# Attention scores formed twice, from parts brought back through HBM; slots with six buffers

## The chip, the cores and the metric

One of the eight cores of a Trainium2 chip runs the whole program. The metric is the time on the device in microseconds of one execution.

## The reference

A decoder of two layers on 16 sequences of 128 tokens with 256 features, all in float32. Each of six sublayers is added to its input and normalised:

```python
x = _layernorm(x + _L0_attn_ref(x, ...))      # 16 heads of 16, causal
x = _layernorm(x + _L0_xattn_ref(x, ctx_512, itok, ...))   # 8 experts, dense, weighted by gates
x = _layernorm(x + _L0_ffn_ref(x, ...))       # attention with scaled scores and a gate, then routing, one expert a token
x = _layernorm(x + _L1_attn_ref(x, ...))      # rotary attention
x = _layernorm(x + _L1_xattn_ref(x, ctx_512, ctx_512, ...)) # cross attention
x = _layernorm(x + _L1_ffn_ref(x, ...))       # 8 experts, 6 of them a token, and a shared one
```

Attention is the same each time: `softmax(q k^T / 4) v` over 128 queries and 128 keys, for 16 heads.

## The kernel before

The program is a row of blocks, one after another: attention stage CAUSAL, `experts0`, attention stage SCALED, `routing`, `slots`, attention stages ROTARY and CROSS, `experts1`. All engines meet between blocks. An attention stage goes over 16 tiles (one sequence of 128 tokens each). The code of every engine is written out step by step by hand; in one step the engines work at up to four tiles at once: p (projection), a (scores, one tile behind), c (weighted values), l (output and normalisation). Semaphores carry the order; each engine works strictly in the order of its own code, and so does a queue of transfers.

For one tile TensorE transposes x, makes q and k (QK) and v, transposes the high and low parts of k (`kparts`) and of q (`qhigh`, `qlow`), and multiplies four heads at a time against a block-diagonal `kdiag` (the function `scores`, queries on partitions). VectorE finds the row maxima, ScalarE takes the exponential head by head with the maximum as bias (`softmax_numerators`), TensorE transposes the result (`probs_to_keys`, 16 transposes), VectorE copies it to `probsT`, and TensorE weighs v with it (`weighted_values`, L538) into `OTB`, which ScalarE copies to `oT` (L597). SyncE loads x and stores the result, and after four loads issues what a later block needs (`prefetch`). In SCALED, GpSimd first fills the table `routed` in HBM and splits the biases of the slots.

`slots` goes over 23 groups of 128 routed rows with four buffers, in a loop of the hardware (`Fori`), an expert's two products with a normalisation, a GELU and two more normalisations.

## Time and profile before

| | us |
|---|---|
| median of 3 runs | 1725.94 (1720.92 to 1726.95) |
| the profiled execution, its own time | 1720.96 |
| its span in the trace | 1719.1 |
| TensorE busy | 1495.5, 87% |
| VectorE, ScalarE, GpSimd busy | 1192.0, 786.6, 420.0 |
| mean granted TensorE clock | 0.941 |

The span runs from the first to the last instruction of the profiled execution, its own time is some 2 us longer. Matmuls overlap in the pipeline and their ends are modelled, so that the distance from start to start says more about TensorE than its busy time.

### The profile page before, as it was taken

How to read it: one execution, taken by the hardware profiler on the slowest of the kernel's cores; microseconds unless marked ns; L12 is line 12 of the kernel's file. 1: busy time of each engine (PE TensorE's matmuls, PEld its weight loads, DVE VectorE, ACT ScalarE, POOL GpSimd, SP SyncE). 2: the span in 40 equal slices, each digit the busy share in tenths (PEclk: the TensorE clock that was granted, in tenths of full speed). 3: DMA queues.
4: the chain of work that ended last, by engine and by line, in shares of the span. 5: the costliest groups of instructions: out<-in, count | busy, mean ns of one | idle time of the engine just before them, and what ended most of it. 6: DMA issues, size and time to landing. Idle time of an engine off the chain costs nothing. (4 is left out here: it accounts for less than half of the span.)

```text
span 1719.1 us, 32058 instructions
## 1 busy us (share of the span) xinstructions
PE 1495.5 (87%) x9738; PEld 1121.9 (65%) x9761; DVE 1192.0 (69%) x2551; ACT 786.6 (46%) x2075; POOL 420.0 (24%) x522
## 2 busy tenths in 40 slices
PE   6999979999999849999745888599997999779997
PEld 4666669998899726666542444366664677468886
DVE  4888854555454728888622777599995999757777
ACT  4676621222222127777412433477764777523332
POOL 2121131111020022232214777222111222160000
PEclk9999989999999969999857999799997999879999
DMA  5200030001000163000033221000003001010000
GB/s 171 87 23 20 16 105 25 25 12 37 12 25 0 37 256 124 19 18 18 13 134 101 57 61 44 16 20 18 24 16 122 24 31 31 18 35 1 26 13 25
DMA packets 52524, 79.97 MB, mean 47 GB/s; under 512 B 9044, under 2 KB 41813, under 8 KB 51676
## 3 DMA queue, kind: packets, MB, share of 16 engines
q1 hardware_dynamic: 48476, 66.51, 11.8%
q0 software_dynamic: 3968, 12.48, 1.9%
q8 instruction: 40, 0.66, 0.2%
q14 instruction: 40, 0.33, 0.1%
HBM read 53.93 MB, written 25.95 MB: 46 GB/s over the span
## 5 line engine op out<-in xcount | busy, mean ns | idle before, releaser
L549 ACT ACTIVATE probs<-bank,negmax 128x128 f32<-128x128 f32 x1024 | 288.3, 385 | 81.1 <-DVE negmax L707 74.9
L747 POOL TENSOR_TENSOR qlow<-qk,qhigh 128x512 fp32r<-128x512 f32 x64 | 85.1, 1330 | 531.9 <-ACT qhigh L593 531.9
L943 ACT ACTIVATE hid_high<-bank 128x512 fp32r<-128x512 f32 x128 | 76.5, 598 | 273.9 <-PE bank L897 273.9
L707 DVE TENSOR_REDUCE negmax<-bank 128x4 f32<-128x512 f32 x256 | 171.9, 685 | 33.5 <-PE bank L523 32.2
L973 DVE SCALAR_TENSOR_TENSOR hid_low<-bank,hid_high 128x512 fp32r<-128x512 f32 x128 | 87.5, 689 | 141.1 <-ACT hid_high L943 138.8
L703 DVE COPY probsT<-bank 128x512 f32<-128x512 f32 x256 | 169.4, 684 | 14.5 <-PE bank L423 12.7
L423 PE MATMUL bank<-ident,probs 128*128 128x128 f32 x1024 | 150.3, 280 | 0.0
L911 PE MATMUL bank<-wb_high,hid_high 128*128 128x256 f32 x512 | 144.3, 282 | 0.0
L913 PE MATMUL bank<-wb_high,hid_low 128*128 128x256 f32 x512 | 144.2, 282 | 0.0
L912 PE MATMUL bank<-wb_low,hid_high 128*128 128x256 f32 x512 | 144.1, 281 | 0.0
L522 PE MATMUL bank<-kdiag,qhT 128*128 128x512 f32 x256 | 131.5, 514 | 3.0 <-ACT probs L549 2.4
L423 PEld LDWEIGHTS bank<-ident,probs 128*128 128x128 f32 x1024 | 111.5, 141 | 25.4 <-issue 21.0
L538 PE MATMUL bank<-probsT,v 128*32 128x128 f32 x2048 | 99.4, 283 | 3.2 <-DVE probsT L703 1.2
L538 PEld LDWEIGHTS bank<-probsT,v 128*32 128x32 f32 x2048 | 43.1, 108 | 90.0 <-issue 63.6
L523 PE MATMUL bank<-kdiag,qlT 128*128 128x512 f32 x256 | 101.5, 397 | 0.0
L895 PE MATMUL bank<-xT_high,wa_high 128*128 128x512 f32 x256 | 101.2, 395 | 0.0
L896 PE MATMUL bank<-xT_low,wa_high 128*128 128x512 f32 x256 | 101.0, 395 | 0.0
L897 PE MATMUL bank<-xT_high,wa_low 128*128 128x512 f32 x256 | 101.0, 395 | 0.0
L477 PE MATMUL bank<-wqkv,xT 128*128 128x512 f32 x192 | 96.5, 627 | 2.8 <-ACT xT L573 2.8
L912 PEld LDWEIGHTS bank<-wb_low,hid_high 128*128 128x128 f32 x512 | 96.5, 188 | 1.3
L911 PEld LDWEIGHTS bank<-wb_high,hid_high 128*128 128x128 f32 x512 | 96.4, 188 | 1.3
L913 PEld LDWEIGHTS bank<-wb_high,hid_low 128*128 128x128 f32 x512 | 96.4, 188 | 0.0
(266 smaller groups left out, 3433.3 us busy)
## 6 DMA issues: line engine op xcount, KB each, us to landing
x_dram<-xo SPq DMA_DIRECT2D x48, 128.0 KB, 1.7
x<-x_dram SPq DMA_DIRECT2D x48, 128.0 KB, 2.0
routed_dram<-fill POOLq DMA_DIRECT2D x1, 5934.0 KB, 19.0
t_row<-routed_dram SPq DMA_DIRECT2D x23, 258.0 KB
w_raw<-in_wa SPq DMA_DIRECT2D x8, 512.0 KB, 3.5
w_raw<-in_wb SPq DMA_DIRECT2D x8, 512.0 KB, 3.5
wa<-in_wa SPq DMA_DIRECT2D x1, 4096.0 KB, 12.2
wb<-in_wb SPq DMA_DIRECT2D x1, 4096.0 KB, 23.3
```

The lines of the kernel that those rows point to most:

```text
L423: ins = pe.transpose(dst[:, k * P:(k + 1) * P], src_of(k), ident[:])
L522: pe.matmul(s[:], qhT[:, g, :], kdiag[:, g], start=stage != CAUSAL, stop=False)
L523: pe.matmul(s[:], qlT[:, g, :], kdiag[:, g], start=False, stop=True).then_inc(s_made, 1)
L538: ins = pe.matmul(OTB[HP * r:HP * (r + 1), g * P:(g + 1) * P], v[c.p][:, HG * g + r, :], probsT[g % 2][:, r, :], start=True, stop=True, sk ...
L549: ins = act.activation(probs[g][:, r, :], SB[g % 2][:, r * P:(r + 1) * P], ACT.Exp, bias=negmax[:, g, r:r + 1])
L703: dve.tensor_copy(probsT[g % 2][:].rearrange("p r q -> p (r q)"), PTB[g % 2][:]).then_inc(probsT_kept, 1)
L707: dve.tensor_reduce(negmax[:, g, :], SB[g % 2][:].rearrange("p (r k) -> p r k", r=HG), AX.X, ALU.max, negate=True).then_inc(max_kept, 1)
L895: pe.matmul(z[:], wah[u][:, k, w], xTh[:, k, cols(g)], start=k == 0, stop=False)
L896: pe.matmul(z[:], wah[u][:, k, w], xTl[:, k, cols(g)], start=False, stop=False)
L911: pe.matmul(o, hidh[i % 2][:, c, w], wbh[u][:, c, :], start=c == 0, stop=False)
L912: pe.matmul(o, hidh[i % 2][:, c, w], wbl[u][:, c, :], start=False, stop=False)
L913: ins = pe.matmul(o, hidl[i % 2][:, c, w], wbh[u][:, c, :], start=False, stop=c == HC - 1)
```

## The change

Each attention stage now makes the scores twice, once with queries on partitions (for the maxima alone) and once with keys on partitions, so that the exponential comes out as the weighted values need it. q and k of all heads lie in one array `raw`; TensorE transposes it (four transposes), ScalarE keeps the high part and VectorE the low part. SyncE stores the parts in five transfers to an HBM buffer (`put_parts`), and they are brought back by four transfers for each kind of scores (`forms`), each to 48 partitions, 16 dimensions of a head times 3 parts, 1 KB a run: a plain array, and one in which the other operand stands block-diagonally for two heads. Those for the scores by query (`q_plain`, `k_diag`) are issued by SyncE, those for the scores by key (`k_plain`, `q_diag`) by ScalarE, at the end of its step and a step later. The maxima are transposed, split and put into two more rows of `q_diag` by four small transfers (`put_max`), against rows of ones in `k_plain`, so that the exponential needs no bias and takes 512 columns at once.

A step now spans six tiles, and a stage 21 steps; the loops are written out. There are 4 buffers for v, 5 for xb. GpSimd makes `raw` in ROTARY. The fill of `routed` and the split of the biases stand in CAUSAL in place of SCALED. Prefetches are issued by ScalarE, two a step from the fourth step on; `wb` is loaded in `routing`. `slots` has six buffers, no hardware loop, and the second product (c) stands two tiles behind the first (a) in place of one.

```diff
+SLOT_BUFFERS = 6
...
+        parts = [dram(f"parts_dram_{i}", [P, 3, 2 * D]) for i in range(2)]
...
-            probsT = [sb(f"probsT_{i}", [P, HG, P]) for i in range(2)]
...
+            qpl, kpl = ([sb(f"{n}_plain_{i}", [P, 4, D], F32R) for i in range(2)] for n in ("q", "k"))
+            qdi, kdi = ([sb(f"{n}_diag_{i}", [P, 2, 4, D], F32R) for i in range(2)] for n in ("q", "k"))
...
+            def part_rows(i, which, j):
+
+                return parts[i].rearrange("(q j d) s n -> j (d s) q n", q=4, j=2)[j][:, :, which * D:(which + 1) * D]
+
+            def forms(queue, a, made, plain, diag, which, done):
+
+                i = a.p
+                queue.wait_ge(parts_out[i], 80 * (a.u + 1))
+                if a.b >= 2:
+                    queue.wait_ge(made, 4 * a.n - 4)
+                for j in range(2):
+                    rows = slice(64 * j, 64 * j + 48)
+                    queue.dma_start(plain[i][rows].bitcast(F32), part_rows(i, which, j)).then_inc(done[i], 16)
+                    queue.dma_start(diag[i][rows, j].bitcast(F32), part_rows(i, 1 - which, j)).then_inc(done[i], 16)

...
+                def put_parts(a):
+
+                    i = a.p
+                    if a.b >= 2:
+                        sp.wait_ge(s_form[i], 64 * a.u)
+                        sp.wait_ge(t_form[i], 64 * a.u)
+                    high, low = qkh[i][:].bitcast(F32), qkl[i][:].bitcast(F32)
+                    sp.wait_ge(hi_kept, a.n + 1)
+                    sp.dma_start(parts[i][:, 0, :], high).then_inc(parts_out[i], 16)
+                    sp.dma_start(parts[i][:, 2, 0:D], high[:, 0:D]).then_inc(parts_out[i], 16)
+                    sp.dma_start(parts[i][:, 1, D:2 * D], high[:, D:2 * D]).then_inc(parts_out[i], 16)
+                    sp.wait_ge(lo_kept, a.n + 1)
+                    sp.dma_start(parts[i][:, 1, 0:D], low[:, 0:D]).then_inc(parts_out[i], 16)
+                    sp.dma_start(parts[i][:, 2, D:2 * D], low[:, D:2 * D]).then_inc(parts_out[i], 16)
+
+                def put_max(a):
+
+                    i = a.p
+                    sp.wait_ge(mTh_kept, a.n + 1)
+                    sp.wait_ge(mTl_kept, a.n + 1)
+                    for j in range(2):
+                        for k, m in enumerate((mTh, mTl)):
+                            row = 64 * j + 48 + k
+                            sp.dma_start(qdi[i][row:row + 1, j].rearrange("a q (b n) -> a (q b) n", b=2).bitcast(F32),
+                                         m[i][8 * j:8 * j + 8].bitcast(F32)).then_inc(m_put[i], 16)
+
...
+                for s in range(STEPS):
+                    a1, a2, a5 = at(s - 1), at(s - 2), at(s - 5)
+                    if a1:
+                        put_parts(a1)
+                    if s >= 1 and at(s + 1):
+                        load(at(s + 1))
+                    if a1:
+                        forms(sp, a1, s_made, qpl, kdi, 0, s_form)
+                    if a2:
+                        put_max(a2)
+                    if a5:
+                        store(a5)
...
+                def pair_products(to, g, plain, diag, mask, inc):
+                    beta, up = g // 2, g % 2
+                    for v_ in range(2):
+                        q = 2 * up + v_
+                        n = slice(beta * P, (beta + 1) * P)
+                        o = to[:, v_ * D:(v_ + 1) * D]
+                        if stage == CAUSAL:
+                            pe.matmul(o, identb[:], mask[:, 0:2, :], start=True, stop=False)
+                        ins = pe.matmul(o, plain[:, q, n], diag[:, :, q, n], start=stage != CAUSAL, stop=True)
+                    ins.then_inc(inc, 1)
+
...
+                def scores_by_key(c, g):
+                    if g == 0:
+                        pe.wait_ge(t_form[c.p], 64 * (c.u + 1))
+                        pe.wait_ge(m_put[c.p], 64 * (c.u + 1))
+                    wait(pe, pT_kept, 4 * c.n + g - 1)
+                    pair_products(PT[g % 2], g, kpl[c.p], qdi[c.p], maskk, st_made)
...
+                def numerators(c, g):
+                    act.wait_ge(st_made, 4 * c.n + g + 1)
+                    wait(act, av_made, 4 * c.n + g - 3)
+                    act.activation(pT[g][:].rearrange("p r q -> p (r q)"), PT[g % 2][:], ACT.Exp, scale=float(DK) ** -0.5).then_inc(pT_kept, 1)
...
+                        forms(act, a, st_made, kpl, qdi, 1, t_form)
+                    if s >= 3:
+                        for to, what in later[:2]:
+                            act.dma_start(to, what).then_inc(big_loaded, 16)
+                        later = later[2:]
+                for to, what in later:
+                    act.dma_start(to, what).then_inc(big_loaded, 16)
+                prefetched[0] += 16 * len(prefetch)
+                wait(act, big_loaded, prefetched[0])
...
+                    dve.memset(kdi[i][:].bitcast(F32).rearrange("p j q n -> p (j q n)"), 0.0).then_inc(cleared, 1)
+                    dve.memset(qdi[i][:].bitcast(F32).rearrange("p j q n -> p (j q n)"), 0.0).then_inc(cleared, 1)
...
-                dve.memset(kdiag[:].bitcast(F32).rearrange("p g r k -> p (g r k)"), 0.0).then_inc(kdiag_cleared, 1)
...
                     sp.dma_start(rows[:, :, D:2 * D], x2.rearrange("b p n -> p b n")).then_inc(row_loaded, 16)
+                    sp.dma_start(wb[:], t["wb1"]).then_inc(wb_loaded, 16)
+                    sp.wait_ge(wb_loaded, 16)
...
-                    return (n, n % 4, n // 4) if 0 <= n < SLOTS else None
-
-                for n in range(3):
-                    step(*(s(n - back) for back in range(4)))
-                with eng.Fori(0, (SLOTS - 3) // 4) as j:
-                    for u in range(3, 7):
-                        step(*((j * 4 + (u - back), (u - back) % 4, j + (u - back) // 4) for back in range(4)))
-                for n in range(SLOTS, SLOTS + 3):
-                    step(*(s(n - back) for back in range(4)))
+                    return (n, n % SLOT_BUFFERS, n // SLOT_BUFFERS) if 0 <= n < SLOTS else None
+
+                for n in range(SLOTS + 4):
+                    step(*(s(n - back) for back in (0, 1, 3, 4)))
 
             with nc.Block() as block:
...
-            attention(SCALED, [(wa[:], t["wa1"]), (wb[:], t["wb1"])])
-            routing(posu, meta, se)
+            attention(SCALED, [(wa[:, k], t["wa1"][:, k]) for k in range(KT)])
+            wb = scope.enter_context(nc.sbuf_tensor("wb", [P, E, HC, D], F32))
+            routing(posu, meta, se, wb)
```

Of TensorE in a ROTARY step, before: the qk transposes of tile a end, those of probs of tile c follow, then the output product of tile l. `probs_kept` comes from ScalarE.

```order
L423 MATMUL bank<-ident,att 128x128 [waits att_kept]
L423 MATMUL bank<-ident,att 128x128
L423 MATMUL bank<-ident,qlow 128x128 [waits oT_kept,qlow_kept]
L423 MATMUL bank<-ident,qlow 128x128 x3
L423 MATMUL bank<-ident,probs_3 128x128 [waits probsT_kept,probs_kept]
L423 MATMUL bank<-ident,probs_3 128x128 x3
L423 MATMUL bank<-ident,probs_3 128x128 [waits probsT_kept,probs_kept]
L423 MATMUL bank<-ident,probs_3 128x128 x3
L509 MATMUL bank<-wo,attT 128x256 [waits res_done,attT_kept]
```

The same place after: the scores by query (L474 with `q_plain`), the transposes of att, then the scores by key (L474 with `k_plain`), then the output product. `s_form` and `t_form` count the landings of the loads of SyncE and of ScalarE, `m_put` those of the maxima.

```order
L474 MATMUL bank<-k_diag_2,q_plain_2 128x256 [waits max_kept,s_form_1]
L474 MATMUL bank<-k_diag_2,q_plain_2 128x256
L474 MATMUL bank<-k_diag_2,q_plain_2 128x256 [waits max_kept,mTl_kept,mTh_kept]
L474 MATMUL bank<-k_diag_2,q_plain_2 128x256
L457 MATMUL bank<-ident,att 128x128 [waits att_kept]
L457 MATMUL bank<-ident,att 128x128
L474 MATMUL bank<-q_diag_2,k_plain_2 128x256 [waits pT_kept,m_put_0,t_form_0]
L474 MATMUL bank<-q_diag_2,k_plain_2 128x256
L474 MATMUL bank<-q_diag_2,k_plain_2 128x256 [waits pT_kept]
L474 MATMUL bank<-q_diag_2,k_plain_2 128x256
L463 MATMUL bank<-wo,attT 128x256 [waits res_done,attT_kept]
```

The transposes of probs are gone, and the first product by key waits for a transfer (`t_form_0`, `m_put_0`) and stands ahead of the output product.

Of ScalarE in a ROTARY step after, from the end of one step to the start of the next (`av_made` is TensorE's last weighted values, `parts_out` the landing of the five stores, `st_made` the scores by key):

```order
L629 COPY oT<-bank 128x512 [waits o_made,av_made]
L382 DMA k_plain_2<-parts_dram 48x4x256 [waits st_made,parts_out_1]
L383 DMA q_diag_2<-parts_dram 48x4x256
L382 DMA k_plain_2<-parts_dram 48x4x256
L383 DMA q_diag_2<-parts_dram 48x4x256
L586 CAST qk_high_2<-bank 128x512 [waits parts_out_1,parts_made]
L591 COPY xT<-bank 128x256 [waits v_made,xT_made]
L577 ACTIVATE probsT_2<-bank 128x512 [waits av_made,st_made]
L597 COPY attT<-bank 128x256 [waits proj_made,attT_made]
L577 ACTIVATE probsT_2<-bank 128x512 [waits av_made,st_made] x3
```

The four loads stand behind the copy of oT, and the copy of attT stands behind the first numerators of the next step.

Of SyncE in a ROTARY step after (L408 to L413 are the five stores, L382 and L383 the loads for the scores by query, L423 the maxima):

```order
L408 DMA parts_dram<-qk_high_2 128x512 [waits hi_kept,t_form_1,s_form_1]
L409 DMA parts_dram<-qk_high_2 128x256
L410 DMA parts_dram<-qk_high_2 128x256
L412 DMA parts_dram<-qk_low_2 128x256 [waits lo_kept]
L413 DMA parts_dram<-qk_low_2 128x256
L392 DMA x_2<-x_dram 128x256 [waits xb_done,xT_made]
L382 DMA q_plain_2<-parts_dram 48x4x256 [waits s_made,parts_out_1]
L383 DMA k_diag_2<-parts_dram 48x4x256
L382 DMA q_plain_2<-parts_dram 48x4x256
L383 DMA k_diag_2<-parts_dram 48x4x256
L423 DMA q_diag_2<-max_high_2 1x8x128 [waits mTl_kept,mTh_kept]
```

Before there were a load of x and a store of xo here; the stores of a tile now also wait for both kinds of loads of the tile two before (`t_form_1`, `s_form_1`).

## Rows read from the trace of the kernel before

**Rows 1.** the page, its first line

```profile
span 1719.1 us, 32058 instructions
```

**Rows 2.** busy us (count) of PE, PEld, DVE, ACT, POOL by stage, clock, DMA, GB/s

```profile
9.05:224.00 214.95, 200.12 (x1450) 134.33 (x1472) 172.02 (x322) 138.24 (x401) 42.62 (x48) 0.99 0.18 57
...
606.20:861.80 255.60, 210.95 (x1504) 144.62 (x1504) 191.82 (x401) 155.50 (x464) 70.39 (x89) 0.92 0.20 74
...
918.90:1085.30 166.40, 132.67 (x460) 74.24 (x460) 108.47 (x368) 59.88 (x139) 106.69 (x161) 0.93 0.18 51
...
1085.30:1301.40 216.10, 197.31 (x1408) 126.64 (x1408) 183.35 (x353) 141.00 (x417) 42.60 (x48) 0.96 0.06 20
...
1301.40:1502.20 200.80, 181.22 (x1424) 130.64 (x1424) 171.65 (x321) 137.99 (x400) 42.65 (x48) 0.95 0.14 46
```

**Rows 3.** timeline, ScalarE's copies of oT, two in each attention stage

```profile
100.06 0.59 ACT L597 COPY oT<-bank 128x512 f32<-128x512 f32 x1 [1.36 <-PE bank L538]
...
173.00 0.59 ACT L597 COPY oT<-bank 128x512 f32<-128x512 f32 x1 [1.36 <-PE bank L538]
...
719.60 0.58 ACT L597 COPY oT<-bank 128x512 f32<-128x512 f32 x1 [0.91 <-PE bank L538]
...
800.05 0.59 ACT L597 COPY oT<-bank 128x512 f32<-128x512 f32 x1 [0.90 <-PE bank L538]
...
1176.89 0.58 ACT L597 COPY oT<-bank 128x512 f32<-128x512 f32 x1
...
1261.48 0.59 ACT L597 COPY oT<-bank 128x512 f32<-128x512 f32 x1
...
1395.25 0.59 ACT L597 COPY oT<-bank 128x512 f32<-128x512 f32 x1 [0.51 <-PE bank L538]
...
1463.28 0.59 ACT L597 COPY oT<-bank 128x512 f32<-128x512 f32 x1 [0.51 <-PE bank L538]
```

**Rows 4.** timeline of TensorE in one ROTARY step (start us, us, line)

```profile
1179.71 1.04 PE L423 MATMUL bank<-ident,probs 128*128 128x128 f32 x8
...
1180.58 1.03 PE L509 MATMUL bank<-wo,attT 128*128 128x256 f32 x4
...
1182.96 0.42 PE L538 MATMUL bank<-probsT,v 128*32 128x128 f32 x8
...
1183.81 1.88 PE L477 MATMUL bank<-wqkv,xT 128*128 128x512 f32 x4
...
1185.62 0.42 PE L538 MATMUL bank<-probsT,v 128*32 128x128 f32 x8
...
1186.94 1.02 PE L492 MATMUL bank<-wqkv,xT 128*128 128x256 f32 x4
```

**Rows 5.** the page's costliest groups (busy us, mean ns | idle before)

```profile
L943 ACT ACTIVATE hid_high<-bank 128x512 fp32r<-128x512 f32 x128 | 76.5, 598 | 273.9 <-PE bank L897 273.9
...
L703 DVE COPY probsT<-bank 128x512 f32<-128x512 f32 x256 | 169.4, 684 | 14.5 <-PE bank L423 12.7
```

**Rows 6.** timeline of SyncE's queue, one issue

```profile
22.38 0.43 SPq L396 DMA_DIRECT2D wqkv<-in_wqkv  x1
```

**Rows 7.** the page's DMA issues (KB each, us from issue to landing)

```profile
x<-x_dram SPq DMA_DIRECT2D x48, 128.0 KB, 2.0
...
routed_dram<-fill POOLq DMA_DIRECT2D x1, 5934.0 KB, 19.0
...
wa<-in_wa SPq DMA_DIRECT2D x1, 4096.0 KB, 12.2
```

**Rows 8.** timeline, first oT of SCALED, first memset and first oT of ROTARY

```profile
652.64 0.58 ACT L597 COPY oT<-bank 128x512 f32<-128x512 f32 x1 [0.19 <-PE bank L538]
...
1085.72 1.76 DVE L735 MEMSET kdiag<- 128x2048 f32 x1 [6.08 <-PEq L1221]
...
1115.92 0.58 ACT L597 COPY oT<-bank 128x512 f32<-128x512 f32 x1 [0.19 <-PE bank L538]
```

**Rows 9.** windows: a stretch across a stage end, columns as in Rows 2

```profile
1290.00:1333.00 43.00, 30.53 (x182) 21.48 (x181) 23.88 (x42) 20.57 (x57) 7.52 (x9) 0.76 0.33 122
```

734 lines of the change are left out of this document (351 added, 383 removed).

## The prediction

> **What bounds the kernel now.** I read the span first [rows 1], then the table of stages, because the change rebuilds four of them and touches one more [rows 2]. The four attention stages take 215.0, 255.6, 216.1 and 200.8 us, together 887.5 us, over half of the run. TensorE is busy in 200 of 215 us, 197 of 216 and 181 of 201 at a granted clock of 0.95 to 0.99; VectorE is second with 172 to 192 us, ScalarE third with 138 to 156, and the DMA share is 0.06 to 0.20. So now the transfers are idle and TensorE's order of work sets the pace. The time of one tile comes from ScalarE's copies of oT, one per tile [rows 3]: CAUSAL 72.94 us over 6 tiles, 12.16 each; SCALED 80.45 over 6, 13.41; ROTARY 84.59 over 7, 12.08; CROSS 68.03 over 6, 11.34.
>
> **What is removed.** Per tile TensorE loses the 16 transposes of probs, eight of which fill 0.87 us (1179.71 to 1180.58) [rows 4], and a net 7 more; with 0.11 us each that is 23 x 0.11 = 2.5 us. VectorE loses four copies of probsT at 0.68 us [rows 5] and the casts to kdiag. ScalarE's sixteen activations become four of 512 columns, about 0.6 us each (the nearest row of that width is hid_high, 598 ns [rows 5]). If engines alone counted, this would be a gain. What comes in its place is a path through HBM: per tile five stores (768 KB), four loads for scores by query, four for scores by key (768 KB each), and four small ones for the maxima. One issue takes a queue 0.43 us [rows 6].
>
> **Where ScalarE's four issues stand.** In a step ScalarE copies oT of tile c, which waits for TensorE's last weighted values of that step, and only then issues the four loads of tile a. TensorE needs them in the very next step, for the first scores by key (call it K0), and everything behind K0 is queued behind that wait. Let E be the end of TensorE's step. Then: 0.2 us to ScalarE's start, 0.6 for the copy [rows 3], the issues, the bytes, the landing.
> - Bounds of the bytes. A load of 4096 KB lands after 12.2 us [rows 7], some 340 GB/s; at that rate 4 x 192 KB take 2.3 us. But these loads fill 48 partitions, not 128. If a partition is filled no faster than in that load (340/128 = 2.7 GB/s), 4 KB per partition take 1.5 us, four in turn 6.1 us. No row shows a load of this size to fewer than 128 partitions. I take the middle, 4.2 us. A byte-free floor is four issues and the landing of one 128 KB load (2.0 us [rows 7]): E + 0.2 + 0.6 + 3 x 0.4 + 2.0 = E + 4.0.
> - With issue and first byte 1.3 and 0.3 at the end (2.0 us less the 0.4 that 128 KB take, as an estimate), K0 is released at E + 0.8 + 1.3 + 4.2 + 0.3 = E + 6.6. The work ahead of K0 (transposes of raw, oT, x and att, two pairs of scores) is worth about 2 us and hides under the wait.
>
> **What follows K0 in the step.** ScalarE's order is numerators of K0, then the copy attT, and the output product waits for attT: K0 0.3, numerators 0.6, attT 0.4, semaphores 0.2, so 1.5 us to the product. QK is 1.81 us start to start (1183.81 to 1185.62) [rows 4], so half of it, 0.9, for the product and for V; a pair of fp32r products of 256 columns is taken as 0.3 (a single pass of 512 columns is a quarter of the four matmuls' 1.81, halved: 0.23, and waits), a group of weighted values 0.4 [rows 4]. Sum in ROTARY: 1.5 + 0.9 + four pairs of scores (1.2; K1 lies under the 1.5) + four groups (1.6) + QK 1.8 + V 0.9 + the transpose of the maxima 0.1 = 8.0 us. CROSS has half-length K and V contractions, -0.9: 7.1. CAUSAL adds masks to the pairs, +1.1: 9.1. SCALED adds the transpose of gated and a second product, and its last numerators stand behind tanh_q and the copy of raw: +1.6, 9.6.
>
> **Per tile, then:** CAUSAL 15.7 (before 12.16), SCALED 16.2 (13.41), ROTARY 14.6 (12.08), CROSS 13.7 (11.34): +3.5, +2.8, +2.5, +2.4, in all 11.2 x 16 = +179 us.
>
> **SyncE's side does not decide.** The five stores of a tile wait for ScalarE's loads of the tile two before (the same HBM buffer), so they start at E + 6.7; 0.43 x 5 of issue and some 1.7 us more till the last has landed give E + 10.5; its own four loads take 5.8 more, E + 16.3, that is 1.7 us into the step after next, ahead of K0's 6.6. The maxima are put at the end of the step, 4 x 0.43 + 2.0 = 3.7 us into the next, also ahead. If the loads for K0 came early, this chain would be next: about 16 us over two steps.
>
> **Other edits.**
> - Stage starts: four memsets of 1.76 us [rows 8] in place of one, and three trips through HBM before the first oT. The first oT of ROTARY stands at 1115.92 - 1085.30 = 30.6 us; I count 39.5 after (7.5 memsets, 3 raw, 2 splits, 3.5 stores, 5.8 loads, 5 scores, 6 loads, 7 to the end). With shorter steps that lack new tiles at the end, each stage has about 4.5 more beside its 16 tiles: +18.
> - SCALED no longer starts with the fill: its first oT stands at 652.64 - 606.20 = 46.4 [rows 8], 15.8 more than in ROTARY, of which three longer tiles explain 4: -12.
> - The fill (19.0 us of transfers [rows 7]) and the constants now run beside CAUSAL's loads, and ScalarE issues the constants: bound 0 below, 19 + 15 above; I take +15. wa in SCALED and the weights in CROSS: 0 to 12 each [rows 7], +4 each, +8.
> - wb is loaded under routing, whose VectorE chain is longer than it: 0; uncovered it would be 12.2 [rows 7]. Slots get 27 steps for 26 and keep VectorE's order: 166.4/26 [rows 2] is 6.4 for a full step, the added one is partly empty, +3. Loops written out: 0, and nothing bounds it but a few instruction fetches. A constant more, and memsets: +1.
> These make +33.
>
> **The sum.** 179 + 33 = +212 us on the profiled execution's own 1720.96 us, which lies 5 us under the median of the runs shown: 1933, as a median about **1935 us**. The likeliest case has its own range, 1860 to 2010.
>
> **The rivals.**
> 1. *Full rate.* The 48 partitions take bytes like 128 do: K0 at E + 4.7, 1.9 x 64 + 8 = 130 us less, 1803. For it: nothing else uses the DMA engines. Chance 0.15.
> 2. *Narrow entry.* The loads take 6.1 us: 1.9 x 64 + 8 more, 2063. Against: 16 engines work on each load; for: they end in few partitions. Chance 0.17. The Trainium skill, "SBUF — State Buffer", section "Door 1: The DMA port swizzle", states that partitions 0 to 63 reach only 8 of 16 ports, and that two transfers to the two halves serialize. By its figure of 27.2 GB/s a port and with partitions 32 to 47 on the ports of 0 to 15, the four loads would take 4.8 us, and the sum would be 1971 (an estimate from that page); no run shown here tests it.
> 3. *The other side: K0 is not the gate.* If the loads were in by E + 2.8, TensorE's own work with its waits would rule: about 10.8 in ROTARY, 10.0 in CROSS, 12.3 in CAUSAL, 12.4 in SCALED, -58 us over all tiles, and with 33 - 16 of overhead 1680. It turns at E + 3.3, where all gains and losses cancel; the floor above is 4.0. Against it stands the 2.0 us landing of a single small load [rows 7]. Chance 0.1.
> 4. *Clock.* In a stretch where TensorE is busy 30.5 of 43 us the granted clock averages 0.76 of 2.4 GHz, part of it at 1.2 [rows 9]; the new step has TensorE idle for some 4 us and busy about two thirds. At 0.76 the 8 us behind K0 become 10.5: +160, 2093. Against: that stretch holds one long gap of a stage's end, not many short ones. Chance 0.1.
>
> **How the numbers follow.** My forecast has 0.48. Rivals 3 and 4 lie outside (0.2); the rest asks for 1780 to 2080. About 0.5% is what a measurement of this kernel can tell from no change. Faster by more: rival 3, 0.1. Within it: only if full rate meets a much shorter step, 0.04. Slower: 0.86.
>
> **What would show it.** In the new trace TensorE should wait in every step at the first by-key product, for the DMA into k_plain or q_diag, some 2 to 4 us; the oT copies should stand 14 to 16 us apart; landing of ScalarE's four loads 5 to 7 us after the first issue. SCALED's first oT should come about 40 us after its start. I am wrong if that wait names another releaser, or if the by-key loads land within 3 us.

## The result, and the profile after

The changed kernel takes 2136.07 us (median of 4 runs, 2132.84 to 2137.63), the kernel before 1725.91 beside it: 1.2381 times as long, interval 1.2353 to 1.2409. The forecast was 1935, range 1780 to 2080: right in direction, and 200 us short.

First the page of the changed kernel (busy us by engine, then TensorE's granted clock and the transfers in 40 slices of the span):

```profile
span 2135.8 us, 27368 instructions
...
PE 1568.7 (73%) x8992; PEld 1158.0 (54%) x8992; DVE 962.2 (45%) x2212; ACT 515.9 (24%) x1069; POOL 373.6 (17%) x502
...
PEclk8887878999999877777658996887866766658999
DMA  5878773000000285665262214777747877730000
```

VectorE and ScalarE lost the work they were to lose (1192 to 962 us, 787 to 516). TensorE lost transposes and yet its busy time rose, from 1495.5 to 1568.7 us; its clock is at 6 to 8 tenths where attention runs.

The windows by stage answer to [rows 2] (columns as there), with routing and slots between SCALED and ROTARY:

```profile
9.05:344.60 335.55, 226.65 (x1424) 146.45 (x1424) 112.96 (x245) 71.66 (x147) 32.18 (x46) 0.79 0.74 169
...
726.80:1065.85 339.05, 231.10 (x1264) 146.85 (x1264) 138.92 (x308) 89.22 (x224) 48.19 (x70) 0.75 0.58 138
1065.85:1125.28 59.43, 21.55 (x100) 21.16 (x100) 9.65 (x38) 4.90 (x9) 15.83 (x18) 0.50 0.57 213
1125.28:1292.80 167.52, 128.84 (x460) 77.07 (x460) 105.42 (x368) 57.95 (x139) 106.51 (x162) 0.92 0.19 51
1292.80:1603.05 310.25, 200.73 (x1168) 129.77 (x1168) 122.41 (x260) 73.77 (x161) 45.12 (x55) 0.76 0.67 138
1603.05:1915.40 312.35, 204.16 (x1184) 142.47 (x1184) 117.35 (x244) 69.23 (x144) 25.41 (x38) 0.67 0.72 153
```

CAUSAL costs 120.6 us more, SCALED 83.5, ROTARY 94.2, CROSS 111.6: 410 together. Slots are 1.1 longer, routing 2.3, `experts0` the same, `experts1` 3.5. So the whole result is made in the attention stages. The transfers' share went from 0.06 to 0.20 up to 0.58 to 0.74, the clock from 0.92 to 0.99 down to 0.67 to 0.79.

The copies of oT answer to [rows 3], two of each stage:

```profile
74.69 0.58 ACT L629 COPY oT<-bank 128x512 f32<-128x512 f32 x1 [0.35 <-PE bank L499]
...
149.88 0.58 ACT L629 COPY oT<-bank 128x512 f32<-128x512 f32 x1 [0.35 <-PE bank L499]
...
852.00 0.58 ACT L629 COPY oT<-bank 128x512 f32<-128x512 f32 x1 [1.39 <-PE bank L499]
...
964.66 0.59 ACT L629 COPY oT<-bank 128x512 f32<-128x512 f32 x1 [1.31 <-PE bank L499]
...
1373.76 0.59 ACT L629 COPY oT<-bank 128x512 f32<-128x512 f32 x1 [0.19 <-PE bank L499]
...
1476.72 0.58 ACT L629 COPY oT<-bank 128x512 f32<-128x512 f32 x1 [0.20 <-PE bank L499]
...
1720.65 0.59 ACT L629 COPY oT<-bank 128x512 f32<-128x512 f32 x1 [0.35 <-PE bank L499]
...
1822.65 0.58 ACT L629 COPY oT<-bank 128x512 f32<-128x512 f32 x1 [0.35 <-PE bank L499]
```

CAUSAL: 75.19 over 4 tiles, 18.8 each; SCALED 112.66 over 6, 18.8; ROTARY 102.96 over 6, 17.2; CROSS 102.00 over 6, 17.0. Of the 410 us, the 15 distances between copies of a stage make 358 (60 x 6.0), and 52 are the longer way to the first copy (47.6, 45.5, 46.1 and 44.8 us after the stage's start, before 28.9, 46.4, 30.6 and 26.4).

What TensorE waited for, in all and how often, in the whole span:

```profile
PE bank L474 <- DMA q_diag<-parts_dram: 114.1, 46, 4.5
PE bank L457 <- DVE att L717: 78.6, 38, 5.9
PE bank L457 <- DMA q_diag<-max_low: 49.7, 19, 4.0
PE bank L474 <- DMA k_diag<-parts_dram: 36.4, 16, 7.4
```

The first stands at K0, the first product by key, as forecast (in CAUSAL at the mask's matmul, 26.0 us more), and the profile puts it down to the by-key loads. K0 waits for two things, though, and the landings in the trace tell which came last: in 41 of the 45 distances of CAUSAL, ROTARY and CROSS it was the maxima (K0 starts 0.1 us behind them, and in ROTARY 0.2 to 0.3 us behind the by-key loads); in SCALED it was the by-key loads, in 13 of 15.

One ROTARY step, between copies of oT at 1459.57 and 1476.72: ScalarE and its queue, then SyncE's queue, then TensorE, with the idle time before a row and its releaser in brackets.

```profile
1459.57 0.59 ACT L629 COPY oT<-bank 128x512 f32<-128x512 f32 x1 [0.19 <-PE bank L499]
1459.63 0.31 ACTq L382 DMA_DIRECT2D k_plain<-parts_dram  x1
...
1461.26 0.67 ACTq L383 DMA_DIRECT2D q_diag<-parts_dram  x1
1462.02 0.58 ACT L586 CAST qk_high<-bank 128x512 fp32r<-128x512 f32 x1 [1.87 <-issue]
```

```profile
1459.76 0.64 SPq L423 DMA_DIRECT2D q_diag<-max_high  x1
...
1461.81 0.64 SPq L423 DMA_DIRECT2D q_diag<-max_low  x1
1462.49 0.47 SPq L398 DMA_DIRECT2D x_dram<-xo  x1
1466.90 0.34 SPq L408 DMA_DIRECT2D parts_dram<-qk_high  x1
...
1470.61 0.32 SPq L382 DMA_DIRECT2D q_plain<-parts_dram  x1
```

```profile
1464.01 0.44 PE L457 MATMUL bank<-ident,att 128*128 128x128 f32 x2 [2.44 <-DVE att L717]
1467.12 1.19 PE L474 MATMUL bank<-q_diag,k_plain 128*128 128x256 f32 x4 [2.67 <-DMA q_diag<-parts_dram]
1468.84 2.08 PE L463 MATMUL bank<-wo,attT 128*128 128x256 f32 x4 [0.52 <-ACT attT L597]
```

K0 is at 1467.12, 7.5 us after ScalarE's first issue; SyncE's stores start at 1466.90, when the same loads have landed (1466.85). The last maxima, issued at 1461.81, landed at 1467.03. The first idle stretch, 2.44 us, comes from the four issues too: ScalarE's `qk_high` starts only behind them, VectorE makes `qk_low` from it at 1462.64 and att behind that, at 1463.53. From K0 to the next copy of oT are 9.6 us. And the windows of that step, cut at K0 and once more at 1470.35:

```profile
1459.57:1467.12 7.55, 2.27 (x16) 1.80 (x17) 3.40 (x7) 1.45 (x3) 1.31 (x3) 0.86 0.72 126
1467.12:1470.35 3.23, 2.71 (x8) 2.14 (x9) 0.00 (x0) 1.36 (x3) 0.00 (x0) 0.50 0.72 245
1470.35:1476.72 6.37, 6.30 (x51) 3.64 (x49) 3.90 (x10) 1.72 (x5) 1.17 (x1) 0.89 0.82 144
```

TensorE comes out of its two waits at a granted clock of 0.50, the lower of its two levels, for 3.2 us. Medians over eleven steps of each stage, worked out from all copies of oT and all first by-key products:

| | oT to K0: forecast, measured | K0 to next oT: forecast, measured |
|---|---|---|
| CAUSAL | 6.4, 7.5 | 9.3, 10.6 |
| SCALED | 6.4, 7.0 | 9.8, 12.4 |
| ROTARY | 6.4, 7.3 | 8.2, 9.9 |
| CROSS | 6.4, 7.1 | 7.3, 9.9 |

(The forecast counted from the end of TensorE's step, 0.2 us ahead of the copy.) The first column misses by 3.3 us in all, 53 us over 16 tiles; the second by 8.2, 131 us. (In SCALED the second alternates between 11.3 and 12.4, mean 11.9; by that mean it would be 7.7 and 123 us. Medians also leave out the tiles beside the fill in CAUSAL and the shorter last steps of a stage.)

### The profile page after: what moved, and what is told of

It reads as the page before. It is cut to its first block and busy times, and to the rows that moved or that the text cites. A ratio compares the mean times of both kernels' runs of the same rounds, so it can differ in the third digit from the quotient of the medians.

```text
span 2135.8 us, 27368 instructions
## 1 busy us (share of the span) xinstructions
PE 1568.7 (73%) x8992; PEld 1158.0 (54%) x8992; DVE 962.2 (45%) x2212; ACT 515.9 (24%) x1069; POOL 373.6 (17%) x502
## 5 line engine op out<-in xcount | busy, mean ns | idle before, releaser
L577 ACT ACTIVATE probsT<-bank 128x512 f32<-128x512 f32 x256 | 153.6, 601 | 639.9 <-PE bank L474 639.2
L474 PE MATMUL bank<-q_diag,k_plain 128*128 128x256 f32 x512 | 167.2, 432 | 118.1 <-DMA q_diag<-parts_dram 114.1
L474 PEld LDWEIGHTS bank<-q_diag,k_plain 128*128 128x128 f32 x512 | 113.1, 264 | 162.2 <-DMA q_diag<-parts_dram 127.1
L474 PE MATMUL bank<-k_diag,q_plain 128*128 128x256 f32 x512 | 166.8, 430 | 37.5 <-DMA k_diag<-parts_dram 36.4
L795 POOL TENSOR_TENSOR rstd<-var,minus_half 128x1 f32<-128x1 f32 x64 | 35.1, 549 | 814.2 <-DVE var L685 814.2
L474 PEld LDWEIGHTS bank<-k_diag,q_plain 128*128 128x128 f32 x512 | 115.8, 261 | 71.6 <-DMA k_diag<-parts_dram 40.6
L463 PE MATMUL bank<-wo,attT 128*128 128x256 f32 x256 | 117.8, 607 | 18.8 <-ACT attT L597 17.1
L457 PE MATMUL bank<-ident,att 128*128 128x128 f32 x128 | 35.5, 370 | 128.4 <-DVE att L717 78.6
L545 PE MATMUL bank<-wqkv,xT 128*128 128x512 f32 x192 | 117.4, 744 | 5.0 <-DVE qk_low L707 3.6
L707 DVE TENSOR_TENSOR qk_low<-bank,qk_high 128x512 fp32r<-128x512 f32 x64 | 44.2, 691 | 143.3 <-ACT qk_high L586 143.3
```

The source lines that it names most:

```text
L463: ins = pe.matmul(TR, attT[:, k, :], w[:, k, :], start=k == 0, stop=k == KT - 1)
L474: ins = pe.matmul(o, plain[:, q, n], diag[:, :, q, n], start=stage != CAUSAL, stop=True)
L545: ins = pe.matmul(QK[:], xT[:, k, :], wqkv[:, stage, k, 0:2 * D], start=k == 0, stop=k == KT - 1)
L577: act.activation(pT[g][:].rearrange("p r q -> p (r q)"), PT[g % 2][:], ACT.Exp, scale=float(DK) ** -0.5).then_inc(pT_kept, 1)
```

## The experiments

Beside each other, as ratios to the kernel before on the same chip:

| kernel | us | ratio (interval) |
|---|---|---|
| by-key loads issued in mid step | 1956 | 1.137 (1.134 to 1.139) |
| by-key loads issued by SyncE | 2087 | 1.211 (1.207 to 1.216) |
| by-key loads of half the columns | 1994 | 1.158 (1.156 to 1.161) |
| TensorE's wait filled | 2084 | 1.210 (1.208 to 1.213) |
| by-key loads at the step's start | 2041 | 1.187 (1.180 to 1.194) |
| the same without the maxima | 1924 | 1.116 (1.112 to 1.120) |
| mid step and attT first | 1931 | 1.124 (1.119 to 1.130) |
| QK ahead of K0 | 2070 | 1.201 (1.198 to 1.204) |
| copies on chip | 1883 | 1.094 (1.088 to 1.099) |
| three edits | 1823 | 1.059 (1.055 to 1.063) |
| four edits | 1819 | 1.058 (1.054 to 1.063) |
| four edits, maxima by GpSimd | 1805 | 1.048 (1.044 to 1.052) |
| and the fill at CAUSAL's end | 1803 | 1.047 (1.044 to 1.050) |
| filled wait, maxima by GpSimd | 2100 | 1.221 (1.218 to 1.224) |

**1. The place of the issue.**

```diff
                         numerators(c, 1)
+                    if a:
+                        forms(act, a, st_made, kpl, qdi, 1, t_form)
...
                         act.copy(oT[:], OTB[:]).then_inc(oT_kept, 1)
-                    if a:
-                        forms(act, a, st_made, kpl, qdi, 1, t_form)
```

> ScalarE's four loads by key are issued in the middle of its step (behind the second numerators) instead of behind the copy of oT; nothing else differs. Theory gate (the prediction's): the step is E to K0, 7.6 us, plus K0 to E, 9.6 us, and only the place of the issue makes K0 late. Then K0 no longer waits for them, TensorE reaches it at about E+4.5 (the transposes of att are the next thing waited for), a tile takes 13.5 to 14.5 us instead of 17 to 18.6, and the time is about 1930 (1900 to 1970). Theory transfers: the queues' engines are the bound, 0.76 of sixteen engines busy in a ROTARY step, 13 us of full use a tile; the loads then only get in the way of SyncE's, the wait moves to k_diag or the maxima, a tile stays at 16 us or more and the time at 2060 or more.

1956 us, 180 less than the changed kernel: in the interval of the first theory. But tiles take 14.0 to 16.4 us on average by stage, not 13.5 to 14.5, and the wait has moved in part, as in the second. No wait for `q_diag<-parts_dram` is among TensorE's eleven largest any more, but the waits for `k_diag`, SyncE's, have grown from 55 us (36.4, and 19.1 at CAUSAL's mask) to 150. Steps come in two kinds. Windows from K0 to the copy of oT, of one without and one after a wait for a transfer:

```profile
1347.31:1355.24 7.93, 7.15 (x57) 4.55 (x57) 3.80 (x10) 3.08 (x8) 1.17 (x1) 1.00 1.00 246
1361.00:1371.30 10.30, 9.71 (x59) 6.21 (x57) 4.73 (x12) 3.08 (x7) 1.16 (x1) 0.70 0.97 171
```

The same 57 matmuls (the 59 of the second row count two transposes of att that were still running) take 7.9 us at full clock and 10.3 after a wait. 7.9 is what the prediction had counted (8.0).

**2. The clock by itself.**

```diff
+                def warm(c, times):
+                    wait(pe, pT_kept, 4 * c.n - 1)
+                    for _ in range(times):
+                        pe.matmul(PT[0][:, 0:D], identb[:], maskq[:], start=True, stop=True)
...
+                    if c:
+                        warm(c, WARM_ATT)
                     if l:
                         pe.wait_ge(att_kept, l.n + 1)
                         transposes(TL, lambda k: att[:, k * P:(k + 1) * P], KT, attT_made)
                     if c:
+                        warm(c, WARM_K0)
                         scores_by_key(c, 0)
```

> In each step TensorE multiplies 12 times ahead of the transposes of att and 16 times ahead of K0 by 256 columns of bf16 into a bank that K0 overwrites; the results are not used. They stand in the time in which TensorE waits now (about 2 and 2.7 us) and take 0.11 us each at full clock, 0.21 at half. Theory clock: the 9.6 us from K0 to the copy of oT are 8 us of work at the full clock, stretched because TensorE comes out of its wait at a granted clock of 0.50; with the wait filled the clock stays up, the stretch falls to 8.0 to 8.4, a tile loses 1.2 to 1.6 us, time 2040 to 2065. Theory clock doesn't matter (waits for ScalarE and VectorE fill the 9.6 us): no change, or 0.2 us a tile slower from the added work: 2130 to 2150.

2084: 52 us less, with more work done; it lies in neither range, 19 us above that of theory clock. The mean clock rose from 0.81 to 0.91. Windows from K0 to the copy of oT, two ROTARY steps:

```profile
1421.95:1429.92 7.97, 7.18 (x57) 4.58 (x57) 3.80 (x10) 3.08 (x8) 1.17 (x1) 1.00 0.78 196
1437.79:1445.72 7.93, 7.15 (x57) 4.55 (x57) 3.80 (x10) 3.08 (x7) 1.17 (x1) 1.00 0.81 198
```

At full clock the medians of that part are 8.8, 9.4, 7.9 and 7.1 us by stage: the forecasts were 9.3, 9.8, 8.2 and 7.3. So the whole excess of the second column is the clock, and against the changed kernel's medians it is 9.5 us over four stages, 152 us over 64 tiles. Summed over all sixty distances between copies it is less: K0 to the copy fell from 607.5 to 486.8 us, by 121. The copy to K0 grew from 460.2 to 532.1, by 72, so that some 50 came back, as measured. The waits say what took the rest:

```profile
PE bank L476 <- DMA k_diag<-parts_dram: 79.2, 32, 8.1
...
PE bank L475 <- DMA k_diag<-parts_dram: 31.6, 6, 11.2
```

111 us where there were 55: once TensorE is faster, SyncE's loads are late.

**3. The bytes of the by-key loads.**

```diff
+            def half_forms(queue, a, made, plain, diag, which, done):
...
+                    queue.dma_start(plain[i][rows, 0:2].bitcast(F32), part_rows(i, which, j)[:, 0:2]).then_inc(done[i], 16)
+                    queue.dma_start(diag[i][rows, j, 0:2].bitcast(F32), part_rows(i, 1 - which, j)[:, 0:2]).then_inc(done[i], 16)
...
-                        forms(act, a, st_made, kpl, qdi, 1, t_form)
+                        half_forms(act, a, st_made, kpl, qdi, 1, t_form)
```

> ScalarE's four loads stand where they were but bring back only half of their columns (the by-key scores of the other heads are computed from what lay there before: part of the computation is left out). Four issues as before, 96 packets each instead of 192. Theory bytes: the time from the last issue to the landing, 5.2 to 5.9 us, is the time of the packets; it halves, K0 comes 2.2 to 2.8 us earlier in each tile, time 1960 to 2000. Theory issue and latency: four issues of 0.3 to 0.8 us and a fixed landing time set it; K0 gains at most 1 us a tile, time 2070 or more. Between them: both in part.

SyncE's loads stay whole; the by-key scores of half of the heads are computed from what lay there before. 142 us less, in the range of theory bytes. From the copy of oT to K0 a ROTARY step has 4.7 us in place of 7.3, and the landings are

```profile
k_plain<-parts_dram ACTq DMA_DIRECT2D x128, 96.0 KB, 2.6
q_diag<-parts_dram ACTq DMA_DIRECT2D x128, 96.0 KB, 2.7
```

against 4.6 and 5.0 us for 192 KB in the changed kernel. Half the packets take 2.6 us off: the four loads' bytes are worth some 5 us where 4.2 were assumed.

**4. The loads alone.** A first measurement used rows that lie behind each other in HBM and went in packets of 2 and 4 KB; the second has packets of 1 KB as the kernel has.

> Nothing of the model: ScalarE issues loads of packets of 1 KB by themselves, each group waited for, twice over. In order: four loads of 192 packets, two to partitions 0 to 47 and two to 64 to 111, as in the changed kernel; three loads of 256 packets to all 128 partitions, so the same 768 packets; two loads to partitions 0 to 47; one to 0 to 47 and one to 64 to 111; one load of 192 packets to 48 partitions; one of 192 packets to 96; one of the same bytes in packets of 4 KB to 48; one of 128 packets to 128. Theory ports (few partitions are filled more slowly): the first group takes 1.5 to 2 times the second, and the load to 48 longer than that to 96. Theory packets (a packet of 1 KB has its time, wherever it goes): first and second alike, 48 and 96 alike, and 4 KB packets faster. Rate of the large load of weights: 768 KB would be 2.3 us.

> The loads by themselves again, nothing of the model. In the first measurement the rows of a partition lay behind each other in HBM and went in packets of 2 and 4 KB; here each 1 KB row of a partition lies 48 (or 96, 128) rows away, as in the changed kernel, so that a packet is 1 KB. Groups in the same order: four loads of 192 packets to partitions 0 to 47 and 64 to 111; three of 256 to all 128; two to 0 to 47; one to 0 to 47 and one to 64 to 111; one to 48; one to 96 partitions. Then four small loads of 4 KB by SyncE (the maxima) alone, and once more beside the four large ones. Theory partitions: 48 partitions take the same bytes more slowly whatever the packet: four loads 6.2 us or more from the first issue, the three loads to 128 partitions 4.3 to 5. Theory packets: with 1 KB packets both take the same, near 6. The small ones: alone 2 us each from issue to landing, beside the large ones 4 us or more if they stand behind them on the same engines, 2 if not.

ScalarE's queue in the second; each COPY marks the landing of the group ahead of it. Four loads to 48 partitions each, three to 128 (768 packets both), then two to the same half, two to different halves, one to 48, one to 96, and the four again beside SyncE's small loads:

```profile
42.93 0.32 ACTq L98 DMA_DIRECT2D plain<-in_x  x1
...
49.34 0.20 ACT L102 COPY mark<-plain 1x16 f32<-1x16 f32 x1 [6.44 <-DMA other<-in_x]
49.57 0.91 ACTq L98 DMA_DIRECT2D plain<-in_x  x2
...
54.24 0.20 ACT L102 COPY mark<-plain 1x16 f32<-1x16 f32 x1 [4.69 <-DMA other<-in_x]
...
58.66 0.20 ACT L102 COPY mark<-plain 1x16 f32<-1x16 f32 x1 [4.22 <-DMA other<-in_x]
...
62.78 0.20 ACT L102 COPY mark<-plain 1x16 f32<-1x16 f32 x1 [3.92 <-DMA other<-in_x]
...
66.01 0.20 ACT L102 COPY mark<-plain 1x16 f32<-1x16 f32 x1 [3.02 <-DMA plain<-in_x]
...
68.73 0.20 ACT L102 COPY mark<-plain 1x16 f32<-1x16 f32 x1 [2.52 <-DMA plain<-in_x]
69.01 6.75 SPq L123 DMA_DIRECT2D rows<-maxima  x8
...
74.58 0.64 ACTq L98 DMA_DIRECT2D other<-in_x  x1
79.44 0.20 ACT L102 COPY mark<-plain 1x16 f32<-1x16 f32 x1 [10.51 <-DMA rows<-maxima]
```

The kernel's four loads take 6.4 us from the first issue (42.93 to 49.34; 6.5 the first time), the same packets to 128 partitions 4.5 and 4.7; 192 packets take 3.0 us to 48 partitions and 2.5 to 96. With packets of 4 KB the four loads took 6.2 and 6.5: it is the partitions, not the packets. In the kernel their landing comes 6.8 to 7.2 us after the first issue (medians by stage). The small loads beside them are not the difference: with them ScalarE's last two issues take 0.64 us in place of 0.47, but the four landed after 6.4 all the same (73.06 to 79.44). What is left is the store of xo and SyncE's own loads that are still under way; that was not tried.

The small loads (SyncE's row of eight issues, four by themselves and four beside the large ones) did suffer. By themselves they had landed 1.7 us after the last of their issues (71.21 to 72.96), beside the four large loads 4.5 us (75.12 to 79.59), 0.2 us behind the large ones. So it goes with the maxima of the changed kernel: in the step shown 5.2 us from their last issue (1461.81) to their landing (1467.03), 0.2 us behind the by-key loads.

By the figure of the Trainium skill, "SBUF — State Buffer", "Door 1: The DMA port swizzle", the bytes of these loads take 4.8 us (an estimate); with the 1.3 and 0.3 of the forecast that is 6.4, and this run agrees. By that estimate the forecast would have been 1971.

**5. Which queue.**

```diff
                         forms(sp, a1, s_made, qpl, kdi, 0, s_form)
+                        forms(sp, a1, st_made, kpl, qdi, 1, t_form)
...
-                    if a:
-                        forms(act, a, st_made, kpl, qdi, 1, t_form)
```

> SyncE issues the four loads by key, right behind its own four, a step earlier than ScalarE did. Theory gate: K0 is free as in the kernel with the issue in mid step; but SyncE's queue now stands at st_made, late in TensorE's step, with the maxima and the store of xo behind it; loads leave at about E-2 and have a step and more to land. A tile 13.5 to 15, 1930 to 2000. Theory transfers: 2060 or more. Theory queue: the maxima come 2 us later and are the new wait at K0 (q_diag<-max_low), a tile of 16, 2050.

2087, 49 less than with ScalarE at its place. K0 comes 6.1 to 6.9 us after the copy of oT (4.7 in SCALED), though the by-key loads were issued a step before. TensorE's largest waits are 139 and 67 us without a named releaser, at the by-key products, and by the landings K0 starts 0.1 us behind the maxima in every step from the second to the twelfth of each stage. That is the third theory, with 2087 for 2050; the second gave 2060 or more as well, but the first experiment had spoken against it.

**6. At the step's start, and without the maxima.**

```diff
                         act.copy(xT[:, 0:n, :], XV[:, 0:n * P]).then_inc(xT_kept, 1)
+                    if a:
+                        forms(act, a, st_made, kpl, qdi, 1, t_form)
...
-                    if a:
-                        forms(act, a, st_made, kpl, qdi, 1, t_form)
```

> ScalarE issues the four loads by key near the start of its step, behind the copy of xT; the bytes are all there. They leave at about E+2.5 and have a whole step to land, and they run while SyncE's stores of the next parts wait for nothing of them. Theory gate alone: as in mid step, 1956. Theory collision (in mid step they run against SyncE's stores and loads, which then land late): here they are out of the way of SyncE's loads, which wait less, 1850 to 1930. Theory transfers (the sum of the packets' time, 13 us of sixteen engines, is the bound, wherever it is put): 1940 to 1980.

None of the three theories: 2041, 85 more than in mid step. One ROTARY step, ScalarE's first issue, SyncE's last maxima, then TensorE:

```profile
1413.55 0.31 ACTq L382 DMA_DIRECT2D k_plain<-parts_dram  x1
```

```profile
1414.18 0.64 SPq L423 DMA_DIRECT2D q_diag<-max_low  x1
```

```profile
1418.49 1.20 PE L474 MATMUL bank<-q_diag,k_plain 128*128 128x256 f32 x4 [3.27 <-issue]
```

K0 comes 4.3 us after the issue of the last 4 KB, and 0.1 us after their landing. Two theories for it were put to a run:

```diff
-                    if a2:
-                        put_max(a2)
...
-                        pe.wait_ge(m_put[c.p], 64 * (c.u + 1))
```

> As the kernel in which ScalarE issues near the start of its step (2041), without the four small loads of the maxima and the waits for them (the exponentials by key then stand without their maxima: part of the computation is left out). There K0 waited for something without a name in 37 steps, 109 us: at 1418.49, 6.6 us after E, though its big loads were a step old. Theory maxima: it was the landing of the maxima, 1.4 us of packets of 512 B that stood behind ScalarE's 768 KB; without them K0 comes at E+3, ROTARY falls from 17.1 to 13.5 or less, time 1850 to 1930. Theory stores (ScalarE's loads make SyncE's stores land after 4.9 us in place of 2.1, and so its own loads late): the wait moves to k_diag, 1980 to 2040.

(The waits of ScalarE and VectorE for `m_put` go too.) 1924, in the range of theory maxima, 117 us less. ROTARY's steps now alternate: K0 stands 3.0 us after the copy of oT or 6.2 to 6.9, where it was 6.6 throughout, and the later ones wait for `k_diag` (158 us in all stages, before 58). So both theories hold in part. Leaving out the four transfers also frees SyncE's queue of their issues, 4 x 0.64 us a tile; this run doesn't part that from their landing.

**7. TensorE's order.**

```diff
+                    if p:
+                        pe.wait_ge(xT_kept, p.n + 1)
+                        wait(pe, lo_kept, p.n)
...
+                        ins.then_inc(qk_made, 1)
                     if l:
                         pe.wait_ge(att_kept, l.n + 1)
```

> The changed kernel with one reordering on TensorE: the product QK of the next tile (1.3 us at full clock, 1.9 and more at half, in CROSS up to 2.3) stands ahead of the transposes of att and of K0, in the time in which TensorE waits, in place of behind the scores by query. Theory gate (E to K0 stays 7.6 us, K0 to E is a sum of what stands behind K0): a tile loses 1.3 to 2.3 us, and the filled wait may keep the clock up some: 1990 to 2045. Theory ring of SyncE or of the transfers: the step is held by stores and loads anyhow, k_diag takes over the wait, less than 30 us won: 2105 to 2136.

(The same lines are gone from behind `scores(a, 3)`.) 2070, between the two. From K0 to the copy of oT fell from 9.9 to 6.2 us in ROTARY, but the copy of oT to K0 grew from 7.3 to 9.6, with waits of up to 6.8 us for `k_diag`: SyncE's chain took over.

> As the kernel with the issue in mid step, and ScalarE copies attT ahead of the first numerators by key instead of behind them. The output product waited 0.5 to 0.7 us for attT in 55 steps, 33 us in all. If TensorE's order bounds a step at that place, 20 to 40 us less than 1956: 1916 to 1936. If the transfers bound it, the wait only moves to k_diag: 1950 to 1960.

```diff
-                    if c:
-                        numerators(c, 0)
                     if l:
                         act.wait_ge(attT_made, l.n + 1)
...
                         act.copy(attT[:], TL).then_inc(attT_kept, 1)
                     if c:
+                        numerators(c, 0)
+                    if c:
                         numerators(c, 1)
```

1931, 25 less than in mid step alone, as the sum of waits said; TensorE's waits for `k_diag` grew from 150 to 197 us meanwhile.

**8. Without the by-key loads.** `k_plain` and `q_diag` hold what `k_diag` and `q_plain` hold:

```diff
+                            act.copy(qdi[a.p][rows, j], qpl[a.p][rows].bitcast(F32)).then_inc(t_form[a.p], 16)
...
-                        forms(act, a, st_made, kpl, qdi, 1, t_form)
...
+                            dve.tensor_copy(kpl[a.p][rows], kdi[a.p][rows, j].bitcast(F32)).then_inc(t_form[a.p], 16)
```

> The four loads by key are gone: k_plain and q_diag hold the same numbers as k_diag and q_plain, and in mid step ScalarE copies q_plain to q_diag and VectorE k_diag to k_plain, two copies each of 48 partitions by 1024 columns, some 1.1 us each. The transfers fall from 13.0 us of sixteen engines a tile to about 8.6. Theory gate then transfers (from the kernel with the issue in mid step, whose steps alternate between 12.0 us without a wait for a transfer and 16.1 us with one): now nearly every step is one without a wait, tiles of 12 to 13.5 us, time 1790 to 1850. Theory ring (the five stores, 3.7 us, and SyncE's four loads, some 5 us, behind each other still come too late): tiles of 14 and k_diag still waited for in each step, 1900 to 1950.

1883, between the two: ROTARY's steps fell to 13.6 us, but `k_diag` was still waited for 41 us, and K0 stood at 4.1 us, 0.1 us behind the landing of the maxima and 1.9 behind their last issue. Two more edits on top:

> Copies on chip in place of the loads by key (1883), and attT ahead of the first numerators, and QK ahead of the transposes of att. In the kernel with copies a ROTARY step of 13.6 us had three waits of TensorE: 0.85 for att, 0.83 for the maxima at K0, 0.72 for attT. Theory sum of waits: the first two lie under QK, the third goes; tiles of 11.3 to 12, 1750 to 1790. Theory maxima (E + 4.0 to K0, by four issues of 0.64 us and a landing): K0 can't come earlier, and only what is behind it gets shorter, by QK and attT, 2.0 to 2.5 us: 1740 to 1780. Theory ring: the stores and loads of SyncE (3.7 and some 5 us, and 2.7 for the maxima ahead of them) make 12.5 to 13, 1820 or more.

(The edits are those of experiment 7.) 1823: theory ring, 95 us of waiting for `k_diag`; steps of 10.6 us alternate with steps of 12 to 15.

```diff
-                    dve.memset(qdi[i][:].bitcast(F32).rearrange("p j q n -> p (j q n)"), 0.0).then_inc(cleared, 1)
...
+                    if s == 0:
+                        for i in range(2):
+                            dve.memset(qdi[i][:].bitcast(F32).rearrange("p j q n -> p (j q n)"), 0.0).then_inc(cleared, 1)
```

> As the kernel with three edits, and at a stage's start two of VectorE's four memsets of 1.76 us stand behind the first tile's raw, and the rows of ones are put while it is made. The first copy of oT stood 43 to 45 us after the first memset. Theory memsets on the path: 3.5 to 8 us less in each of four stages, 15 to 30 us less than the kernel with three edits. Theory loads of x and trips through HBM on the path: under 5 us in all.

1819, 3.5 less, which the intervals do not tell from nothing: these two of the four memsets were not on the path. What the way to the first oT consists of, loads of x and trips through HBM, is argued from the expectation and was not tried.

> The kernel with four edits (1819), and GpSimd issues the maxima. Here the stores of the parts wait for no load by key, only for their own turn: 2.7 us of issues of the maxima and the store of xo stand ahead of them, they start 3.3 to 3.9 us after the copy of oT and could start at 1.9. Theory SyncE's chain bounds (k_diag waited for 95 us; steps alternate between 10 and 15): stores and loads come 1.5 to 2 us earlier in each tile, 60 to 90 us less, 1730 to 1765. Theory transfers (8.6 us of sixteen engines a tile, and clumped): under 30 us, 1790 or more.

```diff
-                    if a2:
-                        put_max(a2)
...
+                    if at(s - 2):
+                        put_max(at(s - 2))
```

1805, 14 less, where 60 to 90 were hoped for: the second theory's side. ROTARY's and CROSS's tiles came to 10.9 and 10.1 us (12.1 and 11.3 in [rows 3]), but SCALED's went from 13.9 to 14.3, and the stages' starts remained. The sixty distances became 26 us shorter in all, the stretches between and behind the attention stages 16 us longer: `routing`, for one, waits for its first rows 13.5 us in place of 10.2. Why GpSimd's transfers do that was not tried.

```diff
-                        pool.dma_start(routed.rearrange("(s p) r -> p s r", p=P),
-                                       fill[:].unsqueeze(1).broadcast_to([P, SLOTS, ROW])).then_inc(filled, 16)
...
                 if stage == CAUSAL:
+                    pool.dma_start(routed.rearrange("(s p) r -> p s r", p=P),
+                                   fill[:].unsqueeze(1).broadcast_to([P, SLOTS, ROW])).then_inc(filled, 16)
...
+                if stage == SCALED:
                     pool.wait_ge(filled, 16)
```

> As the kernel with the maxima on GpSimd, and the fill of routed is issued when CAUSAL ends in place of its middle, and lands beside experts0, where the transfers are at 0.10. In CAUSAL the tiles beside the fill took 17 and 23 us where others took 13. Theory fill in the way: 12 to 16 us less than that kernel. Theory the fill only moves: its 19 to 24 us of transfers hold up experts0's first loads by 5 to 10 us, 0 to 8 less.

1803, no more than the intervals allow for no change, the second theory: CAUSAL's last copy of oT came 18 us earlier, and `experts0` then waited 28.4 us for its first load of acc.

**9. What holds the second chain.** The filled kernel of experiment 2 with the maxima on GpSimd.

> The kernel with TensorE's wait filled (2084), and GpSimd issues the maxima in place of SyncE, so that SyncE's store of xo and its next stores of the parts are no longer behind 2.7 us of issues. In the filled kernel the work from K0 to the copy of oT fell from 9.9 to 7.9 us in ROTARY and from 9.9 to 7.1 in CROSS, 2.2 us over all stages, 140 us if all of it counted; 52 came. Theory second chain: SyncE's stores and loads (k_diag waited for 110 us, before 36) took the rest, and part of it comes back when they start earlier or are not delayed by the maxima's issues: 2020 to 2060. Theory first chain: the stores wait for ScalarE's loads by key anyhow (the same HBM buffer), so SyncE's issues are not what makes them late: 2075 to 2090.

2100, not less than 2084 but 16 more: neither range, and on the side of the second theory (first chain). SyncE's stores start 7 us after the copy of oT as before (ROTARY 7.3, in the filled kernel 7.4), because they wait for ScalarE's by-key loads, so that its own issues are not what makes them late. Most of the 16 does not stand in the steps: of the 10 us by which the profiled executions differ, 9 lie between and behind the attention stages, as in experiment 8.

## Why the prediction missed

**Right.** TensorE was the bound and the transfers idle; ScalarE's four issues at its step's end make the gate, and moving them alone gives back 180 us. The wait stands at the first by-key product, 2.5 us a time (forecast 2 to 4). The work behind K0 is right to 0.5 us a stage at full clock (experiment 2). Slots, wb and `experts0` cost what was said, within 3 us. SyncE's stores start with the landing of ScalarE's loads, at 7.1 us after the copy of oT (forecast E+6.7).

**The clock: the step that failed most.** The prediction knew it as its fourth rival, priced it at 160 us, and gave it 0.1, because the low clock in [rows 9] belonged to one long gap. Many short waits do it here too: 2.4 and 2.7 us, with 0.4 us of work between them, bring TensorE out at 0.50 in this trace, and the same work with the wait filled runs at 1.00. By the medians of experiment 2 it is 152 us, by the sum over sixty distances 121. It was not an alternative to the forecast but came with it: whoever forecasts a wait in each step must price the work behind it at the clock after a wait. The Trainium skill, "TensorE: Matmul & The Clock Gate", "HAM oscillation — how this bites in real kernels", tells of a kernel that waits for transfers in each pass and starts each pass at the low clock; this trace agrees (0.50 after K0).

**The bytes.** "I take the middle, 4.2 us" should have been 4.8 for the loads alone, and in the kernel 5.2 to 5.6 (6.8 to 7.2 less the 1.3 and 0.3 of the forecast); the issues went out with the start of the copy of oT, not after it, which gave 0.5 back, and K0 stands up to 0.3 us behind their landing. Net 53 us.

**The maxima.** "3.7 us into the next, also ahead" was wrong: in three of four stages they landed some 7 us into the step, 0.1 to 0.2 us behind the by-key loads. In this kernel that costs next to nothing, as both land together. It is why moving the loads earlier helped less than hoped (experiments 5 and 6).

**"SyncE's side does not decide."** True as long as K0's path was as slow as measured, and false of everything next to it. With the clock restored, with QK moved, and with the by-key loads gone, the wait went to `k_diag` each time. That is why curing one cause gave back less than its price, 52 of 121 us (152 by the medians), and why the terms can't be undone one by one.

**Stage starts.** 39.5 us to ROTARY's first oT (its terms add up to 39.8) was 46.1, and SCALED's 40 was 45.5. The forecast had +18 - 12 for them, the trace +52; experiment 8 shows that two of the four memsets in that sum were not on the path. The bursts of the fill do show in CAUSAL (a tile of 26.6 us), and moving them saved nothing in all.

The sum, by the medians: 184 us of tiles (53 from the loads, 131 from the clock: 152 less 21 by which the work had been taken too long), some 16 of the rest. Copies of oT stand 17.0 to 18.8 us apart, where 14 to 16 were forecast. No kernel tried is below the one before; what sets the stages' starts with short steps is left open, and so is SCALED.

## What to carry to other kernels

When an edit puts a wait on TensorE's path in each step, price the work behind it at the clock after a wait, and not only the wait. Before calling a second chain harmless, write how far it is behind the first: it is what is left when the first is cured, and it caps every gain. Small transfers that something waits for should not be issued beside large ones (here they then landed with them), and a load's place in the step can matter more than its size or queue.

## What was not expected of the hardware

- Four loads of 192 KB to 48 partitions took 6.4 us, 768 KB to 128 partitions 4.5 to 4.7; two loads to the same half 4.2, one to each half 3.9.
- An issue of a large load took ScalarE 0.44 to 0.47 us alone and mostly 0.6 to 0.8 while SyncE issued too; SyncE's issues of 4 KB took 0.63 to 0.76 us even alone.
- Four loads of 4 KB landed 1.7 us after their last issue by themselves, and 4.5 us after it beside four loads of 192 KB.
- Four transfers of 4 KB a tile, issued beside 768 KB and waited for, cost 117 us over 64 tiles with their issues and waits, by their removal.
- With four small transfers a tile moved from SyncE to GpSimd, `routing` waited for its first rows 13.5 us in place of 10.2.
- A copy of 48 by 1024 took 0.7 us on VectorE and 1.05 on ScalarE (the kernel with copies).
